# Logits of an attention step on two row groups of TensorE, and ScalarE's last turned tile ahead of a norm

## The chip, the cores and the metric

One core of one Trainium2 chip runs the whole program. The metric is the device time of one execution in microseconds; the kernel before was run three times. One further execution was taken with the hardware profiler, and all rows below come from it.

## The reference

x is 2048 x 128 in f32, adj is 2048 x 2048. Four layers follow each other, each of the form x = x + layer(relu(layernorm(x)), adj): two normalized graph layers, a mixture layer, an attention layer (below), and a last product with weights made from adj. The change lies in the attention layer:

```python
R = (S + eye); R = R / R.sum(-1, keepdims=True)          # S is adj
Xf = Xa = X; Z = 0
for n in range(2):
    q = Xa @ W1.T @ W2.T                                  # 2048 x 64
    k = Xa @ W3.T                                         # 2048 x 64
    probs = softmax(q @ k.T)                              # the logits: 2048 x 2048
    A = probs kept up to a mass of 0.9 per row, renormalized   # top-p
    Xf = R @ Xf
    Xa = A @ Xa
    Z = Z + Xf @ U1[n].T + Xa @ U2[n].T
out = layernorm(X + Z) * ln_g + ln_b
```

The logits contract over 64 entries, half of the 128 partitions of a full matmul.

## The kernel before

The program is written per engine, with counted semaphores between the engines; nothing is reordered by a planner, so each engine runs its list in the order in which it is written. Data lie with 128 rows on the partitions (16 blocks of 128 rows). PSUM is one tensor `ps` of 8 banks of 512 columns; its halves (columns 0 to 2047 and 2048 to 4095) are used in turn.

The attention layer runs in two steps (`st`), each over 4 groups (`g`) of 4 tiles (`u`); a tile is 128 rows of the 2048 x 2048 matrix. For each tile, in this order: TensorE forms the logits in a half of PSUM, four chunks of 512 columns (line 778); VectorE takes the negated row maximum (`row_max`, line 1156); ScalarE takes the exponential into `ebuf` with its sum (`exps`, line 487). Then VectorE searches the threshold of each row for the whole group: rounds of masked sums (line 1234, with ScalarE taking the fourth tile in lines 514 and 516), then an exact part (lines 1311 and 1324), then the masking (line 1375). The masked tile is turned by TensorE (`turn_a`, line 796), copied to SBUF by ScalarE (`turned`, line 496), multiplied with the node values by TensorE (`mix_a`, line 806) and scaled out by ScalarE (`mixed`, line 504).

In group 0 the tiles u = 0 and 2 use the lower half of PSUM and u = 1 and 3 the upper one (`half`), so tile 2 waits for the exponential of tile 0, and tile 3 for that of tile 1. All later logits use the lower half and wait for the exponential before them. The logits of group g + 1 are formed between the turning and mixing of group g - 1; those of group 1 are formed while group 0 is searched. The search of group 0 can begin only when its four exponentials are done (`begin` waits on `e_ready`).

q and k are kept transposed, in `qT` and `kT`: 64 partitions of `s1`, 2048 columns each. They are formed by TensorE with `wq` (64 columns, itself a product w1a x w2aT, line 744) and `w3aT` as weights: for step 0 at line 754, for step 1 in `projections` (line 852), the first 12 blocks during the search of the last group and the last 4 after it. ScalarE copies them out of PSUM (`copy`, line 385). In step 0, between tile (0,0) and tile (0,1), TensorE forms a sum into `zxf2` (lines 817 and 818), for which it waits on `z_xf1` (VectorE, line 1143); VectorE adds it at lines 1388 and 1389, and tile (0,1) waits for that. In step 1, between tile (0,3) and tile (1,0), TensorE forms `zxa1` (line 826), once the four exponentials are done.

The weights of the layer are loaded by SyncE's queue (`load`, line 258), in order, seven loads on the semaphore `w3_in`, as soon as the layer's input is ready (`x2`); the matmul that forms `wq` waits for all of them. ScalarE copies `wq` out of PSUM ahead of the square root of the norm `ln4` (`root`, line 371).

The end of step 1: ScalarE's list is turned(3,0), turned(3,1), mixed(3,0), the scaling of norm ln5 (12 blocks, `scaled`, line 379), turned(3,2), mixed(3,1), the scaling of norm ln6 (12 blocks), turned(3,3), mixed(3,2), mixed(3,3). VectorE computes the variances of both norms for the first 12 blocks. Then TensorE turns the last blocks (line 882) and the normalized ones (line 888), forms the messages (line 900) and the product of the last layer (line 919), whose weight tiles SyncE loads as parts of `big` come free (`last_at` gives the place of each).

Of the kernel before, what the change touches and what calls it, by code (L numbers as in the profile page):

```python
# [44 lines left out]
def gnn_kernel(nc, t, out):  # L45
    with ExitStack() as ctx:
# [68 lines left out]

        w1a = wbuf[0:DA, 0:D]
        w2aT = wbuf[0:DA, 128:192]
        w3aT = wbuf[:, 192:256]
        wq = wbuf[:, 256:320]
        u1T = wbuf[:, 320:576].rearrange("p (s c) -> p s c", s=STEPS)  # L120
        u2T = wbuf[:, 576:832].rearrange("p (s c) -> p s c", s=STEPS)
        xfT = arena[:, 0:N]
        rawT = arena[:, N:2 * N]
        lng, lnb = wbuf[:, 832:960], wbuf[:, 960:1088]
        qT, kT = s1[0:DA, 0:N], s1[0:DA, N:2 * N]
        att = big[:, :, :, :].rearrange("p a b c -> p (a b c)").bitcast(F32)

        dist = att.rearrange("p (b n) -> p b n", b=NB)
# [127 lines left out]
        def _(sp):  # L256
# [60 lines left out]
            sp.wait_ge(sg("x2"), 1)  # L317
            load(w1a, t["L2_W1"], "w3_in")
            load(w2aT, t["L2_W2T"], "w3_in")
            load(w3aT, t["L2_W3T"], "w3_in")  # L320
            load(u1T, t["U1T"].rearrange("s p c -> p s c"), "w3_in")
            load(u2T, t["U2T"].rearrange("s p c -> p s c"), "w3_in")
            load(lng, t["ln_g"].partition_broadcast(P), "w3_in")
# [44 lines left out]
        def _(act):  # L368
# [92 lines left out]
            for c in range(NCH):  # L461
                bank = slice(c * CH, (c + 1) * CH)
                act.wait_ge(sg("raw3"), c + 1)
                nc.scalar.activation(s1[:, bank], ps[:, bank], ACT.Relu).then_inc(sg("raw3_out"), 1)
            copy(wq, ps[:, 7 * CH:7 * CH + DA], "wq")
            root("ln4")
            make_weights("raw4")
            act.wait_ge(*stored(ahead["raw3"][0][-1]))
# [1 line left out]
                copy(rawT[:, c * CH:(c + 1) * CH], ps[:, c * CH:(c + 1) * CH], "raw4", c + 1)  # L470
            copy(tail, ps[:, 0:N], "xaT")
            act.wait_ge(*stored(ahead["raw4"][0][-1]))
            copy(qT, ps[0:DA, 0:N], "qT")
            copy(kT, ps[0:DA, 0:N], "kT")
            copy(xfT, ps[:, N:2 * N], "xf1T")
            make_weights("raw5")
            copy(rawT, ps[:, 0:N], "raw5", NCH)
            for st in range(STEPS):
                xT = (pb, pa)[st]

                def exps(g, u):
                    n = st * NB + g * GRP + u
                    act.wait_ge(sg("rowmax"), n + 1)
                    if g >= 2:
                        act.wait_ge(sg("a_turned"), n - 2 * GRP + 1)
                    o = half(g, u)
                    nc.scalar.activation(ebuf[:, g % 2, u, :], ps[:, o:o + N], ACT.Exp, bias=negmax[:, g % 2, u:u + 1],  # L487
                                         accum_out=zsum[:, g % 2, u:u + 1]).then_inc(sg("e_ready"), 1)

                def turned(g, u):  # L490
                    n = st * NB + g * GRP + u
                    act.wait_ge(sg("a_turned"), n + 1)
                    if n >= 2:
                        act.wait_ge(sg("ax"), n - 1)
                    o = turned_half(st, g, u)
                    nc.scalar.activation(atT[:, n % 2, :], ps[:, o:o + N], ACT.Copy).then_inc(sg("at_out"), 1)  # L496

                def mixed(g, u):
                    n = st * NB + g * GRP + u
                    act.wait_ge(sg("ax"), n + 1)  # L500
                    if u == 0:
                        act.wait_ge(sg("a_sums"), st * NG + g + 1)
                    o = mixed_at(st, g, u)
                    nc.scalar.activation(xT[:, g * GRP + u, :], ps[:, o:o + D], ACT.Copy,
                                         scale=asum[:, g % 2, u:u + 1]).then_inc(sg("xa_out"), 1)

                def evaluate(g, k):

                    act.wait_ge(sg("candidate"), (st * NG + g) * EVALS + k + 1)
                    relu_and_sign(g, GRP - 1)  # L510

                def relu_and_sign(g, u):
                    e, t = ebuf[:, g % 2, u, :], cand_f[g % 2][:, u:u + 1]
                    nc.scalar.activation(unread_relu, e, ACT.Relu, scale=-1.0, bias=t,  # L514
                                         accum_out=act_relu[:, u:u + 1]).then_inc(sg("act_sums"), 1)
                    nc.scalar.activation(unread_sign, e, ACT.Sign, scale=-1.0, bias=t,  # L516
                                         accum_out=act_sign[:, u:u + 1]).then_inc(sg("act_sums"), 1)

                def evaluate_early(g, k):

                    done = sums_before(st, g) - 2 * GRP * (EARLY - k)
                    act.wait_ge(sg("candidate"), (st * NG + g) * EVALS + k + 1)
                    for u in range(GRP):
                        if u:
                            act.wait_ge(sg("act_sums"), done + 2 * u)
                        relu_and_sign(g, u)

                for u in range(GRP):
                    exps(0, u)
                for g in range(NG):  # L530
                    if g >= 1:
                        turned(g - 1, 0)
                        if g + 1 < NG:
                            exps(g + 1, 0)
                    for k in range(EVALS - early(g)):
                        evaluate(g, k + early(g))
                        if g == 0:
                            exps(1, k)
                            continue
                        mixed(g - 1, k)  # L540
                        turned(g - 1, k + 1)
                        if g + 1 < NG:
                            exps(g + 1, k + 1)
                    if g >= 1:
                        mixed(g - 1, GRP - 1)
                    if g + 1 < NG:
                        for k in range(EARLY):
                            evaluate_early(g + 1, k)
                if st == 0:
                    copy(tail[:, 0:DONE], ps[:, 0:DONE], "x_first")  # L550
                    copy(qT[:, 0:DONE], ps[0:DA, N:N + DONE], "q_first")
                    copy(kT[:, 0:DONE], ps[0:DA, 0:DONE], "k_first")
                else:
                    copy(tail[:, 0:DONE], ps[:, 0:DONE], "x_last")
                    copy(zx2, ps[:, N:N + DONE], "zxa2")
                    turned(NG - 1, 0)
                    turned(NG - 1, 1)
                    mixed(NG - 1, 0)
                    scaled(zb, zb, range(FRONT), "ln5", ACT.Identity)
                    turned(NG - 1, 2)  # L560
                    mixed(NG - 1, 1)
                    scaled(xb, pa, range(FRONT), "ln6", ACT.Relu)
                    turned(NG - 1, 3)
                    mixed(NG - 1, 2)
                    mixed(NG - 1, 3)
                    continue
                turned(NG - 1, 0)
                for u in range(GRP):
                    if u + 1 < GRP:
                        turned(NG - 1, u + 1)  # L570
                    mixed(NG - 1, u)
                if st == 0:
                    copy(tail[:, DONE:N], ps[:, 0:CH], "x_rest")
                    copy(qT[:, DONE:N], ps[0:DA, N:N + CH], "q_rest")
                    copy(kT[:, DONE:N], ps[0:DA, N + CH:N + 2 * CH], "k_rest")

            copy(tail[:, DONE:N], ps[:, 0:CH], "x_end")
            for c in range(3):
# [9 lines left out]
        def _(pe):  # L588
# [150 lines left out]
            product(zb, "raw3", first=False)  # L739
            turn_back(blocks(s1[:, 0:N]), "raw3", "prod3")  # L740

            pe.wait_ge(sg("w3_in"), 16 * 7)
            pe.wait_ge(sg("x2"), 1)
            nc.tensor.matmul(ps[:, 7 * CH:7 * CH + DA], w1a, w2aT, start=True, stop=True).then_inc(sg("wq"), 1)
            pe.wait_ge(sg("h2"), 1)
            product(pa, "raw4")
            pe.wait_ge(sg("wq_out"), 1)
            turn_back(blocks(rawT), "raw4", "prod4")

            turn(pa, 0, "xaT")  # L750
            pe.wait_ge(sg("xaT_out"), 1)
            for w, name in ((wq, "qT"), (w3aT, "kT")):
                for c in range(NCH):
                    mm = nc.tensor.matmul(ps[0:DA, c * CH:(c + 1) * CH], w, tail[:, c * CH:(c + 1) * CH],
                                          start=True, stop=True)
                mm.then_inc(sg(name), 1)
                pe.wait_ge(sg(name + "_out"), 1)
# [9 lines left out]
            for st in range(STEPS):  # L767
                xa, xT = ((pa, pb), (pb, pa))[st]

                def logits(g, u):  # L770
                    n = st * NB + g * GRP + u
                    if g == 0 and u >= 2:
                        pe.wait_ge(sg("e_ready"), n - 1)
                    if g:
                        pe.wait_ge(sg("e_ready"), n)
                    for c in range(NCH):
                        o = half(g, u) + c * CH
                        mm = nc.tensor.matmul(ps[:, o:o + CH], qT[:, (g * GRP + u) * P:(g * GRP + u + 1) * P],  # L778
                                              kT[:, c * CH:(c + 1) * CH], start=True, stop=True)
                    mm.then_inc(sg("logits"), 1)  # L780

                def turn_a(g, u):
                    n = st * NB + g * GRP + u
# [59 lines left out]
                def projections(b0, cols, q0, k0, name):  # L843
# [5 lines left out]
                    for w, o, which in ((wq, q0, "q"), (w3aT, k0, "k")):  # L849
                        for c in range(cols // CH):  # L850
                            at = b0 * P + c * CH
                            mm = nc.tensor.matmul(ps[0:DA, o + c * CH:o + (c + 1) * CH], w, tail[:, at:at + CH],
                                                  start=True, stop=True)
                        mm.then_inc(sg(which + name), 1)
                    pe.wait_ge(sg("q" + name + "_out"), 1)
# [75 lines left out]
        def _(dve):  # L931
# [219 lines left out]

            def row_max(st, g, u):

                dve.wait_ge(sg("logits"), st * NB + g * GRP + u + 1)
                o = half(g, u)
                v.tensor_reduce(negmax[:, g % 2, u:u + 1], ps[:, o:o + N], AX_X, ALU.max,  # L1156
                                negate=True).then_inc(sg("rowmax"), 1)
# [333 lines left out]
```

## Time and profile before

| | us |
|---|---|
| the three runs | 1477.03, 1481.36, 1488.88 |
| their median | 1481.36 |
| the profiled execution, its own time | 1488.41 |
| its span on the core | 1486.3 |
| VectorE busy | 1091.4 (73%) |
| TensorE matmuls busy | 975.2 (66%) |
| TensorE weight loads busy (beside matmuls) | 577.5 (39%) |
| ScalarE busy | 576.6 (39%) |

VectorE's busy tenths in 40 slices of the span (9 is 90% or more), and the clock that TensorE was granted, in tenths of full speed:

```
DVE  7699983265787685463899999994489999989620
PEclk9989889958979889996557768688655778677799
```

Times in the rows are microseconds from the start of the span. PE is TensorE's matmuls, PEld its weight loads, DVE is VectorE, ACT is ScalarE, SP is SyncE. A row of a timeline gives the start, the duration, the engine, the line, the operation with the tensor written and those read, the number of instructions merged, and in brackets how long the engine had been idle before and what ended that.

### The profile page before, as it was taken

Reading aid. Unit: us, or ns where it says so; the run is one execution under the profiler, and the core shown is the slowest. Engines: PE = TensorE matmul, PEld = TensorE weight load, DVE = VectorE, ACT = ScalarE, POOL = GpSimd, SP = SyncE. Lnnn points to the kernel's source line nnn. Section 1 sums busy time; section 2 is a strip of 40 time slices with the busy share of each in tenths; the row PEclk is TensorE's granted clock in tenths of the full one; section 3 lists DMA queues with packets and bytes.
Section 4 is the critical chain, followed back from the end, with each engine's and each line's share of the span. In section 5 each row is a group of like instructions: output and inputs, shape, how many; then the busy total and the mean of one; then the engine's idle time right before and its main releaser. Section 6 shows DMA issues by size and latency. Waiting matters only on the chain.

```text
span 1486.3 us, 12317 instructions
## 1 busy us (share of the span) xinstructions
PE 975.2 (66%) x3752; PEld 577.5 (39%) x3752; DVE 1091.4 (73%) x2100; ACT 576.6 (39%) x636; POOL 0.9 (0%) x9
## 2 busy tenths in 40 slices
PE   2678768727669688998635646366862746453698
PEld 1233454322224234444214444356420625343664
DVE  7699983265787685463899999994489999989620
ACT  3500100003345564541464646442344564732510
POOL 0000000000000000000000000000000000000000
PEclk9989889958979889996557768688655778677799
DMA  6765000380002212120000000000000000021521
GB/s 241 275 240 198 23 1 1 128 352 1 0 0 85 98 57 85 53 83 34 0 0 1 1 1 1 1 1 1 4 0 0 1 1 1 1 72 42 227 85 29
DMA packets 18678, 89.97 MB, mean 61 GB/s; under 512 B 2400, under 2 KB 7744, under 8 KB 8256
## 3 DMA queue, kind: packets, MB, share of 16 engines
q1 hardware_dynamic: 18624, 89.31, 15.9%
q8 instruction: 26, 0.43, 0.1%
q14 instruction: 28, 0.23, 0.1%
HBM read 71.48 MB, written 17.83 MB: 60 GB/s over the span
## 4 chain that ended last, share of the span: by engine, by line
DVE 52%; PE 25%; issue 7%; ACT 6%; DVEq 6%; DMA 3%; SPq 0%; ACTq 0%
DVE matrix_parts L1234 10%; DVE matrix_parts L1324 5%; PE ps L778 5%; DVE matrix_parts L1311 4%; PE ps L615 4%; PE ps L919 4%; DVE matrix_parts L1156 3%; PE ps L606 3%; DVE matrix_parts L1375 3%; PE ps L806 3%; DVE zb L1114 3%; DVE s L1036 2%; DVEq L1123 2%; DVE arena L990 2%; DMA arena<-in_adj 2%
## 5 line engine op out<-in xcount | busy, mean ns | idle before, releaser
L796 PE MATMUL ps<-ident,matrix_parts 128*128 128x128 f32 x512 | 79.4, 322 | 208.1 <-DVE matrix_parts L1375 166.5
L778 PE MATMUL ps<-s 64*128 64x512 f32 x256 | 169.3, 822 | 54.1 <-ACT matrix_parts L487 45.4
L1234 DVE SCALAR_TENSOR_TENSOR matrix_parts<-matrix_parts 128x2048 f16<-128x2048 f32 x78 | 179.3, 2349 | 2.8 <-issue 0.8
L796 PEld LDWEIGHTS ps<-ident,matrix_parts 128*128 128x128 f32 x512 | 71.6, 169 | 225.2 <-issue 117.8
L496 ACT ACTIVATE matrix_parts<-ps 128x2048 f32<-128x2048 f32 x32 | 59.9, 1875 | 179.5 <-PE ps L796 179.5
L778 PEld LDWEIGHTS ps<-s 64*128 64x128 f32 x256 | 62.2, 253 | 146.5 <-issue 75.1
L514 ACT ACTIVATE matrix_parts<-matrix_parts 128x2048 f16<-128x2048 f32 x50 | 100.1, 2002 | 48.0 <-DVE matrix_parts L1184 23.7
L1156 DVE TENSOR_REDUCE matrix_parts<-ps 128x1 f32<-128x2048 f32 x32 | 73.2, 2289 | 56.8 <-PE ps L778 56.5
L606 PE MATMUL ps<-matrix_parts,s 128*128 (+1 forms) x384 | 91.2, 396 | 20.0 <-DVE matrix_parts L1040 15.1
L487 ACT ACTIVATE matrix_parts<-ps,matrix_parts 128x2048 f32<-128x2048 f32 x32 | 62.9, 1965 | 106.5 <-DVE matrix_parts L1156 106.5
L385 ACT ACTIVATE arena<-ps 128x512 f32<-128x512 f32 (+3 forms) x22 | 23.8, 1101 | 199.6 <-PE ps L649 93.3
L516 ACT ACTIVATE matrix_parts<-matrix_parts 128x2048 f16<-128x2048 f32 x50 | 99.3, 1987 | 0.0
L806 PE MATMUL ps<-pb,matrix_parts 128*128 128x128 f32 x512 | 79.1, 328 | 28.7 <-ACT matrix_parts L496 28.7
L806 PE MATMUL ps<-pa,matrix_parts 128*128 128x128 f32 x512 | 76.6, 321 | 23.8 <-ACT matrix_parts L496 23.8
L806 PEld LDWEIGHTS ps<-pb,matrix_parts 128*128 128x128 f32 x512 | 76.5, 241 | 32.2 <-ACT matrix_parts L496 32.2
L728 PE MATMUL ps<-arena,pb 128*128 128x512 f32 x128 | 68.3, 684 | 29.0 <-DVE zb L1114 28.5
L1324 DVE MAX8 matrix_parts<-matrix_parts 128x8 f32<-128x256 f32 x256 | 85.9, 409 | 0.9 <-issue 0.4
L806 PEld LDWEIGHTS ps<-pa,matrix_parts 128*128 128x128 f32 x512 | 74.0, 234 | 27.1 <-ACT matrix_parts L496 27.1
L1375 DVE SCALAR_TENSOR_TENSOR matrix_parts<-matrix_parts 128x2048 f32<-128x2048 f32 x32 | 73.3, 2347 | 4.9 <-issue 4.9
L1311 DVE SCALAR_TENSOR_TENSOR matrix_parts<-matrix_parts 128x2048 f32<-128x2048 f32 x32 | 74.3, 2341 | 1.0 <-issue 0.4
L606 PEld LDWEIGHTS ps<-matrix_parts,s 128*128 (+1 forms) x384 | 38.5, 101 | 71.6 <-issue 27.2
L615 PE MATMUL ps<-matrix_parts,pa 128*128 128x512 f32 x128 | 57.6, 613 | 7.8 <-DVE marker L1132 7.8
(287 smaller groups left out, 1549.9 us busy)
## 6 DMA issues: line engine op xcount, KB each, us to landing
arena<-in_adj SPq DMA_DIRECT2D x32, 1024.0 KB, 4.8
matrix_parts<-in_adjT SPq DMA_DIRECT2D x16, 1024.0 KB, 7.2
matrix_parts<-layer_weights SPq DMA_DIRECT2D x16, 1024.0 KB, 5.4
layer_weights<-arena SPq DMA_DIRECT2D x8, 1024.0 KB, 3.8
layer_weights<-zb SPq DMA_DIRECT2D x5, 1024.0 KB, 3.8
layer_weights<-s SPq DMA_DIRECT2D x3, 1024.0 KB, 3.8
arena<-in_W SPq DMA_DIRECT2D x1, 1024.0 KB, 9.9
out<-zb SPq DMA_DIRECT2D x4, 256.0 KB, 2.8
```

The source lines that it names most:

```text
L514: nc.scalar.activation(unread_relu, e, ACT.Relu, scale=-1.0, bias=t, accum_out=act_relu[:, u:u + 1]).then_inc(sg("act_sums"), 1)
L516: nc.scalar.activation(unread_sign, e, ACT.Sign, scale=-1.0, bias=t, accum_out=act_sign[:, u:u + 1]).then_inc(sg("act_sums"), 1)
L606: mm = nc.tensor.matmul(ps[:, c * CH:(c + 1) * CH], pair[:, w, j, :], big[:, a, j, c * CH:(c + 1) * CH], start=first and n == 0, stop=last ...
L615: mm = nc.tensor.matmul(ps[:, c * CH:(c + 1) * CH], vec[:, j, :], dist[:, j, c * CH:(c + 1) * CH], start=first and j == 0, stop=j == NB - 1)
L778: mm = nc.tensor.matmul(ps[:, o:o + CH], qT[:, (g * GRP + u) * P:(g * GRP + u + 1) * P], kT[:, c * CH:(c + 1) * CH], start=True, stop=True)
L796: mm = nc.tensor.transpose(ps[:, o:o + P], ebuf[:, g % 2, u, j * P:(j + 1) * P], ident[:, :])
L806: mm = nc.tensor.matmul(ps[:, o:o + D], atT[:, n % 2, j * P:(j + 1) * P], xa[:, j, :], start=(j == 0), stop=(j == NB - 1))
L1156: v.tensor_reduce(negmax[:, g % 2, u:u + 1], ps[:, o:o + N], AX_X, ALU.max, negate=True).then_inc(sg("rowmax"), 1)
L1234: v.scalar_tensor_tensor(out=unread[u], in0=e, scalar=cand_f[p][:, u:u + 1], in1=e, op0=ALU.is_gt, op1=ALU.mult, accum_out=mass[p][:, u:u ...
L1311: v.scalar_tensor_tensor(out=junk[u % 3], in0=e, scalar=cand_f[p][:, u:u + 1], in1=e, op0=ALU.is_le, op1=ALU.mult, accum_out=mass[p][:, u: ...
L1324: ins = v.max(seg_top[:, u, q, :], junk[u % 3][:, q * (N // SEG):(q + 1) * (N // SEG)])
L1375: v.scalar_tensor_tensor(out=e, in0=e, scalar=cut[:, u:u + 1], in1=e, op0=ALU.is_ge, op1=ALU.mult, accum_out=asum[:, g % 2, u:u + 1]).then ...
```

## The change

q and k get a second copy on partitions 64 to 127: the weights `wq` and `w3aT` become 128 columns wide (each the same 64 columns twice) in tensors of their own, so the projections write 128 partitions. W3T is loaded twice, and wq is copied out of PSUM twice. In the logits, chunk c then reads q and k from partitions 0 to 63 for even c and from 64 to 127 for odd c. The last two chunks both add to the semaphore `logits`, and VectorE waits for twice the count. In ScalarE's list at the end of step 1, turned(3,3) and mixed(3,2) come ahead of the scaling of ln6.

```diff
-        w3aT = wbuf[:, 192:256]
-        wq = wbuf[:, 256:320]
+        wq, w3aT = sb("wq", [P, 2 * DA])[:, :], sb("wk", [P, 2 * DA])[:, :]
...
-        qT, kT = s1[0:DA, 0:N], s1[0:DA, N:2 * N]
+        qT, kT = s1[:, 0:N], s1[:, N:2 * N]
...
-            load(w3aT, t["L2_W3T"], "w3_in")
+            load(w3aT[:, 0:DA], t["L2_W3T"], "w3_in")
+            load(w3aT[:, DA:2 * DA], t["L2_W3T"], "w3_in")
...
-            copy(wq, ps[:, 7 * CH:7 * CH + DA], "wq")
+            copy(wq[:, 0:DA], ps[:, 7 * CH:7 * CH + DA], "wq")
+            copy(wq[:, DA:2 * DA], ps[:, 7 * CH:7 * CH + DA], "wq")
...
-            copy(qT, ps[0:DA, 0:N], "qT")
-            copy(kT, ps[0:DA, 0:N], "kT")
+            copy(qT, ps[:, 0:N], "qT")
+            copy(kT, ps[:, 0:N], "kT")
...
                     turned(NG - 1, 2)
                     mixed(NG - 1, 1)
-                    scaled(xb, pa, range(FRONT), "ln6", ACT.Relu)
                     turned(NG - 1, 3)
                     mixed(NG - 1, 2)
+                    scaled(xb, pa, range(FRONT), "ln6", ACT.Relu)
                     mixed(NG - 1, 3)
...
-            pe.wait_ge(sg("w3_in"), 16 * 7)
+            pe.wait_ge(sg("w3_in"), 16 * 8)
...
-            pe.wait_ge(sg("wq_out"), 1)
+            pe.wait_ge(sg("wq_out"), 2)
...
-                    mm = nc.tensor.matmul(ps[0:DA, c * CH:(c + 1) * CH], w, tail[:, c * CH:(c + 1) * CH],
+                    mm = nc.tensor.matmul(ps[:, c * CH:(c + 1) * CH], w, tail[:, c * CH:(c + 1) * CH],
...
-                        mm = nc.tensor.matmul(ps[:, o:o + CH], qT[:, (g * GRP + u) * P:(g * GRP + u + 1) * P],
-                                              kT[:, c * CH:(c + 1) * CH], start=True, stop=True)
-                    mm.then_inc(sg("logits"), 1)
+                        rows = slice(c % 2 * DA, c % 2 * DA + DA)
+                        mm = nc.tensor.matmul(ps[:, o:o + CH], qT[rows, (g * GRP + u) * P:(g * GRP + u + 1) * P],
+                                              kT[rows, c * CH:(c + 1) * CH], start=True, stop=True)
+                        if c >= NCH - 2:
+                            mm.then_inc(sg("logits"), 1)
...
-                dve.wait_ge(sg("logits"), st * NB + g * GRP + u + 1)
+                dve.wait_ge(sg("logits"), 2 * (st * NB + g * GRP + u + 1))
```

The projections of step 1 (line 852) and ScalarE's copies of them change in the same way: `ps[0:DA, ...]` becomes `ps[:, ...]`.

## Rows read from the trace of the kernel before

**Rows 1.** The page's part 4: the chain that ended last, by engine.

```profile
DVE 52%; PE 25%; issue 7%; ACT 6%; DVEq 6%; DMA 3%; SPq 0%; ACTq 0%
```

**Rows 2.** The page's part 5, line 778: busy us, mean ns, idle before.

```profile
L778 PE MATMUL ps<-s 64*128 64x512 f32 x256 | 169.3, 822 | 54.1 <-ACT matrix_parts L487 45.4
```

**Rows 3.** Waits between engines: us in total, times, longest us.

```profile
DVE matrix_parts L1156 <- PE ps L778: 56.5, 9, 26.3
```

**Rows 4.** Timeline of VectorE, both steps.

```profile
670.00 2.29 DVE L1143 TENSOR_TENSOR zb<-pa,ps 128x2048 f32<-128x2048 f32 x1 [3.95 <-DMA layer_weights<-zb]
...
707.11 2.29 DVE L1156 TENSOR_REDUCE matrix_parts<-ps 128x1 f32<-128x2048 f32 x1 [4.54 <-PE ps L778]
...
743.47 2.29 DVE L1156 TENSOR_REDUCE matrix_parts<-ps 128x1 f32<-128x2048 f32 x1
...
1065.54 2.29 DVE L1156 TENSOR_REDUCE matrix_parts<-ps 128x1 f32<-128x2048 f32 x1 [4.54 <-PE ps L778]
...
1079.91 2.29 DVE L1156 TENSOR_REDUCE matrix_parts<-ps 128x1 f32<-128x2048 f32 x1 [1.56 <-PE ps L778]
...
1195.38 2.29 DVE L1156 TENSOR_REDUCE matrix_parts<-ps 128x1 f32<-128x2048 f32 x1 [0.68 <-PE ps L778]
```

**Rows 5.** Stretches: us, busy us (instructions) by engine, granted clock, DMA share, GB/s.

```profile
672.00:682.00 10.00, 9.52 (x65) 8.67 (x64) 3.24 (x6) 2.06 (x2) 0.00 (x0) 0.81 0.21 88
686.00:708.00 22.00, 20.84 (x24) 7.82 (x24) 5.65 (x4) 4.12 (x4) 0.00 (x0) 0.50 0.00 0
1043.00:1047.00 4.00, 3.73 (x9) 1.79 (x10) 0.00 (x0) 0.12 (x1) 0.00 (x0) 1.00 0.15 37
1051.00:1066.00 15.00, 14.02 (x16) 5.18 (x16) 4.45 (x3) 4.54 (x6) 0.00 (x0) 0.51 0.00 0
```

**Rows 6.** The chain, start of step 0: start us, us, what.

```profile
665.54 7.19 PE ps L778 x8
...
686.23 20.86 PE ps L778 x24
...
709.44 2.07 ACT matrix_parts L487 x2
```

**Rows 7.** Timeline of TensorE, group 1 and start of step 1.

```profile
736.24 7.19 PE L778 MATMUL ps<-s 64*128 64x512 f32 x8 [4.77 <-ACT matrix_parts L487]
...
1043.27 7.10 PE L778 MATMUL ps<-s 64*128 64x512 f32 x16 [0.77 <-ACT s L385]
...
1069.97 6.27 PE L826 MATMUL ps<-wbuf,arena 128*128 128x128 f32 x32 [4.47 <-ACT matrix_parts L487]
1076.17 3.70 PE L778 MATMUL ps<-s 64*128 64x512 f32 x8
```

**Rows 8.** The chain in order of time, the layer's start.

```profile
509.48 0.59 SPq L258
...
516.35 0.22 ACT wbuf L385
...
592.83 5.36 PE ps L754 x8
```

**Rows 9.** Timeline of ScalarE, end of step 1.

```profile
1398.32 0.35 ACT L504 ACTIVATE pa<-ps,matrix_parts 128x128 f32<-128x128 f32 x1
1403.60 0.21 ACT L371 ACTIVATE lnstd<-lnvar 128x12 f32<-128x12 f32 x1 [4.93 <-DVE lnvar L1414]
1404.32 4.72 ACT L379 ACTIVATE pa<-residual,lnshift,lninv 128x128 f32<-128x128 f32 x12 [0.50 <-DVE lnshift L1418]
1408.95 1.85 ACT L496 ACTIVATE matrix_parts<-ps 128x2048 f32<-128x2048 f32 x1
```

**Rows 10.** Timeline of TensorE, end of step 1.

```profile
1401.26 4.47 PE L806 MATMUL ps<-pb,matrix_parts 128*128 128x128 f32 x32
1410.85 6.48 PE L806 MATMUL ps<-pb,matrix_parts 128*128 128x128 f32 x32 [5.13 <-ACT matrix_parts L496]
...
1423.17 20.77 PE L919 MATMUL ps<-matrix_parts,zb 128*128 128x512 f32 x48
```

More of the change, by code:

```diff
@@ L550, in _ @@
                     copy(tail[:, 0:DONE], ps[:, 0:DONE], "x_first")
-                    copy(qT[:, 0:DONE], ps[0:DA, N:N + DONE], "q_first")
-                    copy(kT[:, 0:DONE], ps[0:DA, 0:DONE], "k_first")
+                    copy(qT[:, 0:DONE], ps[:, N:N + DONE], "q_first")
+                    copy(kT[:, 0:DONE], ps[:, 0:DONE], "k_first")
                 else:
@@ L573, in _ @@
                     copy(tail[:, DONE:N], ps[:, 0:CH], "x_rest")
-                    copy(qT[:, DONE:N], ps[0:DA, N:N + CH], "q_rest")
-                    copy(kT[:, DONE:N], ps[0:DA, N + CH:N + 2 * CH], "k_rest")
+                    copy(qT[:, DONE:N], ps[:, N:N + CH], "q_rest")
+                    copy(kT[:, DONE:N], ps[:, N + CH:N + 2 * CH], "k_rest")
             copy(tail[:, DONE:N], ps[:, 0:CH], "x_end")
@@ L851, in projections @@
                             at = b0 * P + c * CH
-                            mm = nc.tensor.matmul(ps[0:DA, o + c * CH:o + (c + 1) * CH], w, tail[:, at:at + CH],
+                            mm = nc.tensor.matmul(ps[:, o + c * CH:o + (c + 1) * CH], w, tail[:, at:at + CH],
                                                   start=True, stop=True)
```

## The prediction

> **What bounds the kernel now.** I read the chain of the page first, then its costliest groups, then the waits between engines, and only then the timelines of the stretches that these name. The chain is half VectorE's [rows 1]: mostly the top-p search of the two attention steps, which runs almost without a pause (the two runs of nines in VectorE's busy tenths). The changed matmuls, line 778, hold 5% of the chain. They are 256 MATMULs for 128 calls (32 tiles of 128 rows, four chunks each): every f32 chunk is two passes, each with a weight load [rows 2]. So their price is not 169.3 us but the part for which VectorE waits: nine waits before the row maximum, 56.5 us, the longest 26.3 us [rows 3]. That longest one is the hand-over between the steps; only the tile at its end, 1043.27 to 1046.9 [rows 7], is line 778's. Seven more lie in the start of the two steps, the last, 0.68 us, in the middle of step 1 [rows 4].
>
> **The unit.** At the low clock (0.50 granted from 686 to 708 us [rows 5]) 24 passes took 20.86 us, 0.869 each [rows 6]; a lone tile of eight took 7.19, so its tail is 7.19 - 8 x 0.869 = 0.24 us. At the full clock (1.00 from 1043 to 1047 us [rows 5]) two tiles took 7.10 and one 3.70 [rows 7]: 0.425 a pass, tail 0.30. From a tile's end to the end of its exponential are 2.29 + 2.07 us and 0.06 of hand-over, 4.42 us [rows 4, 6].
>
> **Logits: what alternating row groups can take away.** No row shows two matmuls in different row groups. The bounds are no overlap (8 passes a tile) and full overlap (4). I take 5: the two passes of a chunk stay in one row group and in order, so the second pass of chunk c can run beside the first of chunk c+1, and the first and the last pass run alone: five slots for a lone tile, four more for a tile that follows at once. A lone tile then takes 5 x 0.869 + 0.24 = 4.59 us (low) or 2.43 (full); a following one adds 3.47 or 1.70.
>
> The Trainium skill, TensorE: Matmul & The Clock Gate, Part 3 (packing small matmuls), says that matmuls in distinct row groups run at the same time, start some 4 ns apart and finish in program order, and gives 3.07 times for four 32-row tiles. By its span model a pair would cost one slot, four slots a tile, and the two starts below would give some 3 us more than I take. No run here shows it.
>
> *Step 0.* Tile (0,0), 665.54 to 672.73 [rows 6], hides little: the sum that follows on TensorE also waits for VectorE's L1143, which waited for a store until 670.00 and ended at 672.29 [rows 4]. So 0.4 us, with -0.5 to +2 for the clock of the work behind it. Tiles (0,1) to (0,3) start at 686.23, and the search begins when the last exponential is out, 20.86 + 4.42 = 25.28 us later. Now (0,3) needs the half of PSUM that (0,1) held, so the new chain is tile, 4.42, tile, 4.42 (tile (0,2) fits in between): 18.0 us at the low clock, 13.7 at the full. Gain 7.3 to 11.6. The clock: in 20.84 us of these matmuls it stayed at 0.50, while the 128-row matmuls from 672.66 on had it at 1.00 before their end (mean 0.81 [rows 5]). Whether it rises in the new form no row shows; I take **8.5**, nearer the low-clock end, as these tiles' own row is at that level.
>
> *Step 1.* Tiles (0,0) and (0,1) ran at the full clock from 1043.27 [rows 7], (0,2) and (0,3) at 0.51 from 1051.48 [rows 5]; the last exponential was out at 1065.50 + 4.42 = 1069.92, 26.65 after the start. Now: (0,0) ends at 2.43, its exponential at 6.85, which frees the half for (0,2); at the low clock (0,2) ends at 11.44, (0,3) at 14.91, its exponential at 19.33: gain 7.3. At the full clock the two row maxima follow each other and the end is 16.0: gain 10.6. I take **8.5** again. Then the tile (1,0), 3.70 us behind the projection of line 826, kept VectorE waiting for 1.56 us [rows 4, 7]; 1.27 us less leaves 0.3: gain **1.3** (0 to 1.6).
>
> *The rest.* Group 1's tiles end just ahead of their use (736.24 + 7.19 = 743.43 against a row maximum at 743.47 [rows 4, 7]); no wait, so no gain. In the later groups one wait of 0.68 us at 1195.38 [rows 4] goes: **0.7**. All other saved time of TensorE lies under the search: nothing. The second semaphore increment costs nothing there.
>
> **Projections on 128 columns.** The same count of passes, of the same 512 columns; weight loads lie beside the matmuls, and the copies to s1 have the same length per partition: 0. The second of the first pair took 5.36 us where 3.70 is the full-clock price of eight passes [rows 7, 8]; if the clock stays up in the new form, up to 1.7 us are gained, on the path. I take 0.
>
> **What is added on the path.** Around 510 us the chain runs through SyncE's issue of the seven step-3 loads, then the wq matmul, ScalarE's copy of wq and the root of the norm [rows 8]. One more load of W3T is one more issue, 0.59 us, ahead of four other loads, for the last of which the wq matmul waits; the second copy of wq is 0.22 us ahead of the root. VectorE's norm and the product behind it wait for both, with their hand-overs **-0.9**. The new count on wq_out is reached long before TensorE asks for it, a whole product later.
>
> **ScalarE's order at the end.** Before, ScalarE finished mixed(3,1) at 1398.67, sat until 1403.60 for the variance of ln6, scaled twelve blocks until 1409 and only then turned tile (3,3) at 1408.95; TensorE stood still for it, and its last mixing ran from 1410.85 to 1417.33 [rows 9, 10]. Now turned(3,3) runs in the idle time, 1401.4 to 1403.3; mixed(3,2) waits for the mixing that ends at 1401.26 + 4.47 = 1405.73 and ends at 1406.1. The root of ln6, queued behind it, is late by 2.5 us: with the same 0.72 to the first block and 4.65 for twelve, they end at 1411.5. The last mixing (3.6 to 6.5 us from 1405.7) is done by 1409.3 to 1412.2, so mixed(3,3) ends near 1411.9 instead of 1417.75: 5.85 us. What is late next is ln6, then TensorE's transposes, messages and the final product (1423.17 before). A pause of up to 2.8 us ahead of the transposes may bring them the low clock, so 3.0 to 5.85; I take **5.0**. SyncE's loads that wait for ax and xa_out are released earlier too; the final product reads those tiles last.
>
> **The sum.** 0.4 + 8.5 + 8.5 + 1.3 + 0.7 + 5.0 - 0.9 = 23.5 us. Against the profiled execution, 1488.41 (its span 1486.3), that is 1464.9. That execution lies 7 us over the median of the runs shown, 1481.36; against the median it is **1458 us**. With all lower ends the gain is -0.5 + 7.3 + 7.3 + 0 + 0.7 + 3.0 - 0.9 = 16.9, with all upper ends 2 + 11.6 + 10.6 + 1.6 + 0.7 + 5.85 + 1.7 - 0.9 = 33: 1448 to 1464, and with the scatter of runs 1446 to 1467.
>
> **Rivals.**
>
> *The row groups don't overlap.* f32 passes may be held one behind the other as now. For it: nothing in the trace shows two at once. Against it: the chunks write to different banks and read different partitions, and with a weight load ahead of every pass a pass already takes 0.425 us, so those loads lie beside matmuls. Then only ScalarE's order and the additions count: 5.0 - 0.9 = 4.1, 1477 us (1474 to 1480).
>
> *Every change of row group empties the array.* A pass lasts 0.822 us on average, but the 256 take only 169.3 / 256 = 0.661 of the engine each [rows 2]: 0.16 is hidden by the next, and with four changes a tile this is 0.64 us (at the low clock, with more hidden, I allow 1.4). It strikes seven tiles on the path, six of group 1 that have no slack (the row of 736.24), and some twelve in the middle groups, where the wait at 1195.38 shows that TensorE is just in time: 25 x 0.64 to 1.4 = 16 to 35 us, less 4.1: 1493 to 1512, middle 1502. It makes the kernel slower by 1% from (4.1 + 14.8) / 25 = 0.76 us a tile on. Against it: line 778 follows line 826's 128-row matmuls without a gap (1069.97 + 6.27 = 1076.24 against a start at 1076.17 [rows 7]), a larger change of shape.
>
> The Trainium skill, TensorEngine Tiling (Array Packing), Key Properties, says that changing the tiling mode drains the engine, changing only the tile does not. By that rule this rival is excluded; the row at 1076.17 shows no drain even for a change of mode.
>
> *ScalarE's order brings nothing* (ln6 late by as much as the mixing is early): 1463 us, inside the likeliest case's range.
>
> **How the numbers follow.** Overlap as above 0.68, no overlap 0.22, emptying 0.10. A measurement of this kernel tells 1%, 14.8 us, from no change. The likeliest case is faster by more than that but for 0.02; the emptying is slower by more but for 0.02: faster 0.66, same 0.26, slower 0.08. The range takes the likeliest case and the no-overlap case up to 1478: 1446 to 1478.
>
> **What would show it.** Line 778 in step 0's start: 5 passes' worth (4.6 us or less) a lone tile, busy time near 110 us instead of 169; unchanged under the first rival, over 7.8 under the second. VectorE's waits on it fall from 56.5 us to about 40. W3T is issued twice, and the root of ln4 comes 0.9 us later against x2. ScalarE's L496 for tile (3,3) stands ahead of the second L371 of the end, and the final product starts 5 us earlier against the last masking. The forecast is wrong if a tile keeps its eight slots, or if the search's rounds become longer.

## The result and the profile after

The changed kernel takes 1457.74 us (median of 4 runs, 1454.00 to 1461.45) against 1483.92 (4 runs, 1477.03 to 1488.88) for the kernel before: ratio 0.9837, with a 95% interval of 0.9806 to 0.9868. The ratio is an estimate from all runs and need not be the quotient of the two medians (0.9824). That is 1.6% faster, beyond the 1% that this measurement can tell from no change. The forecast was 1458.0 us, 23.5 below the median of 1481.36 then on record; between the medians here lie 26.2 us.

The profiled execution took 1461.31 us, its span is 1459.1; before, 1488.41 and 1486.3. In the code after, line 778 has become 780, 826 is 829, 817 and 818 are 820 and 821, 1143 is 1146, 1156 is 1159, 1388 is 1391, 806 is 809 and 919 is 922; in e5, e6 and e8 some are one higher still. Part 4 of the page after, the chain by engine, answers to [rows 1]:

```profile
DVE 58%; PE 20%; DVEq 6%; ACT 6%; issue 5%; DMA 4%; SPq 0%; ACTq 0%
```

TensorE's share fell from 25% to 20%. The page's group for line 780 (busy us, mean ns, idle before) answers to [rows 2]:

```profile
L780 PE MATMUL ps<-s 64*128 64x512 f32 x256 | 84.2, 792 | 84.4 <-ACT matrix_parts L488 75.2
```

The count is the same, 256, and the mean time of one nearly so (792 ns for 822); the engine's busy time has halved, 169.3 / 84.2 = 2.01. About two passes are in flight where one was. A part of this factor is a higher clock in step 1, as the rows below show. The waits of the page after (us in total, times, longest) answer to [rows 3]:

```profile
DVE matrix_parts L1159 <- PE ps L780: 34.3, 4, 24.8
```

Of nine waits four are left. The longest is the hand-over between the steps, which ends with the first tile.

TensorE's timeline in step 0 of the kernel after (start us, us) answers to [rows 6]; each x8 is one tile of four chunks:

```profile
664.21 3.79 PE L780 MATMUL ps<-s 64*128 64x512 f32 x8 [3.68 <-ACT arena L385]
671.01 0.79 PE L820 MATMUL ps<-wbuf,arena 128*128 128x128 f32 x2 [3.02 <-DVE zb L1146]
...
685.98 6.01 PE L780 MATMUL ps<-s 64*128 64x512 f32 x16 [4.71 <-DVE zb L1392]
694.35 3.53 PE L780 MATMUL ps<-s 64*128 64x512 f32 x8 [2.35 <-ACT matrix_parts L488]
702.39 3.79 PE L780 MATMUL ps<-s 64*128 64x512 f32 x8 [4.51 <-ACT matrix_parts L488]
```

A lone tile at the low clock takes 3.79 us, not 7.19: (3.79 - 0.24) / 0.869 = 4.1 slots by the prediction's unit, where it took five. From the start of tile (0,1), 685.98, to that of tile (1,0), 702.39, it is 16.41 us; before it was 25.32, from 686.23 [rows 6] to this row of the kernel before:

```profile
711.55 7.19 PE L778 MATMUL ps<-s 64*128 64x512 f32 x8 [4.47 <-ACT matrix_parts L487]
```

The same view for the start of step 1 answers to [rows 7]:

```profile
1034.22 3.70 PE L780 MATMUL ps<-s 64*128 64x512 f32 x16 [0.78 <-ACT s L385]
1040.76 1.99 PE L780 MATMUL ps<-s 64*128 64x512 f32 x8 [2.84 <-ACT matrix_parts L488]
1042.96 1.99 PE L780 MATMUL ps<-s 64*128 64x512 f32 x8 [0.21 <-ACT matrix_parts L488]
1049.46 5.26 PE L829 MATMUL ps<-wbuf,arena 128*128 128x128 f32 x32 [4.51 <-ACT matrix_parts L488]
1054.65 1.99 PE L780 MATMUL ps<-s 64*128 64x512 f32 x8
```

Two tiles take what one took, 3.70 us, and a lone one 1.99: at the same clock a lone tile is shorter by a factor of 1.90 (7.19 / 3.79, low) or 1.86 (3.70 / 1.99, full). Tile (1,0) starts 20.43 us after tile (0,0); before, 32.90 [rows 7]. VectorE's timeline of the kernel after, both steps, answers to [rows 4]:

```profile
668.67 2.29 DVE L1146 TENSOR_TENSOR zb<-pa,ps 128x2048 f32<-128x2048 f32 x1 [3.95 <-DMA layer_weights<-zb]
...
681.31 2.29 DVE L1391 TENSOR_TENSOR pb<-ps,wsum 128x2048 f32<-128x2048 f32 x1 [7.59 <-PE ps L821]
...
1042.82 4.49 DVE L1159 TENSOR_REDUCE matrix_parts<-ps 128x1 f32<-128x2048 f32 x2 [2.01 <-PE ps L780]
...
1057.75 2.29 DVE L1159 TENSOR_REDUCE matrix_parts<-ps 128x1 f32<-128x2048 f32 x1
```

The row maximum of tile (1,0), which waited 1.56 us at 1079.91 [rows 4], now (1057.75) waits for nothing. Stretches of the kernel after, the clock being the number behind the five busy times, answer to [rows 5]:

```profile
671.01:681.31 10.30, 10.26 (x64) 10.07 (x64) 2.51 (x5) 2.06 (x2) 0.00 (x0) 0.71 0.18 74
...
686.00:692.00 6.00, 5.99 (x16) 2.35 (x16) 2.09 (x1) 0.00 (x0) 0.00 (x0) 0.61 0.00 0
...
702.00:706.00 4.00, 3.61 (x8) 1.18 (x8) 3.30 (x13) 2.54 (x5) 0.00 (x0) 0.50 0.00 0
1034.00:1038.00 4.00, 3.70 (x16) 1.67 (x16) 1.67 (x1) 0.08 (x1) 0.00 (x0) 1.00 0.14 37
1040.00:1045.00 5.00, 3.97 (x16) 1.38 (x16) 2.99 (x2) 2.77 (x4) 0.00 (x0) 1.00 0.00 0
```

The first is the sum behind tile (0,0). Step 0's tiles stayed close to the low clock; tiles (0,2) and (0,3) of step 1 had the full one, where before they had 0.51 [rows 5].

The chain of the kernel after at the layer's start answers to [rows 8]:

```profile
506.10 0.55 SPq L257
...
509.41 0.47 SPq L257
...
509.92 3.96 DMA wbuf<-in_ln_b
...
514.65 0.34 ACT wq L385 x2
```

Last, the end of step 1 of the kernel after, ScalarE's timeline, then TensorE's; they answer to [rows 9, 10]:

```profile
1378.65 1.88 ACT L497 ACTIVATE matrix_parts<-ps 128x2048 f32<-128x2048 f32 x1 [2.71 <-PE ps L799]
1383.02 0.37 ACT L505 ACTIVATE pa<-ps,matrix_parts 128x128 f32<-128x128 f32 x1 [2.49 <-PE ps L809]
1383.29 0.20 ACT L371 ACTIVATE lnstd<-lnvar 128x12 f32<-128x12 f32 x1
1383.99 4.73 ACT L379 ACTIVATE pa<-residual,lnshift,lninv 128x128 f32<-128x128 f32 x12 [0.50 <-DVE lnshift L1421]
1388.62 0.35 ACT L505 ACTIVATE pa<-ps,matrix_parts 128x128 f32<-128x128 f32 x1
```

```profile
1389.03 0.66 PE L885 MATMUL ps<-ident,pa 128*128 128x128 f32 x4 [2.47 <-ACT pa L505]
...
1396.04 20.77 PE L922 MATMUL ps<-matrix_parts,zb 128*128 128x512 f32 x48
```

Turned(3,3) (1378.65) stands ahead of the root of ln6 (1383.29), which has no wait of its own: it stands behind mixed(3,2), which waits 2.49 us for TensorE.

Laid side by side by marks that both traces have:

| stretch | before, us | after, us | gain | predicted |
|---|---|---|---|---|
| up to the residual that gives x2, ahead of all changed work | 505.93 | 503.78 | 2.15 | - |
| that residual to the marker behind ln4 | 18.07 | 18.62 | -0.55 | -0.9 |
| marker to L1143/L1146 (projections) | 146.00 | 146.27 | -0.27 | 0 |
| L1143/L1146 to the sum's use at L1388/L1391 (tile (0,0)) | 11.56 | 12.64 | -1.08 | 0.4 |
| that use to the start of tile (0,1) | 4.67 | 4.67 | 0.00 | 0 |
| step 0, start of tile (0,1) to start of tile (1,0) | 25.32 | 16.41 | 8.91 | 8.5 |
| the rest of step 0, to tile (0,0) of step 1 | 331.72 | 331.83 | -0.11 | 0 |
| step 1, tile (0,0) to the projection L826/L829 | 26.70 | 15.24 | 11.46 | 8.5 |
| that projection to the row maximum of tile (1,0) | 9.94 | 8.29 | 1.65 | 1.3 |
| that row maximum to the first masking of the last group | 294.24 | 293.58 | 0.66 | 0.7 |
| that masking to the final product | 49.02 | 44.71 | 4.31 | 5.0 |
| final product to the end | 63.13 | 63.06 | 0.07 | 0 |
| sum | 1486.3 | 1459.1 | 27.2 | 23.5 |

The first row isn't the change's: over the profiled executions of this study that residual starts between 498.25 and 506.17 us. Without it the change brought 25.05 us in these two executions, against 23.5 predicted.

### The profile page after: what moved, and what is told of

Same layout as the page of the kernel before. It is cut to its first block, busy times and chain, and to the rows that moved or that the text cites. A ratio compares the mean times of both kernels' runs of the same rounds, so it can differ in the third digit from the quotient of the medians.

```text
span 1459.1 us, 12319 instructions
## 1 busy us (share of the span) xinstructions
PE 887.2 (61%) x3752; PEld 542.5 (37%) x3752; DVE 1091.1 (75%) x2100; ACT 577.9 (40%) x637; POOL 0.9 (0%) x9
## 4 chain that ended last, share of the span: by engine, by line
DVE 58%; PE 20%; DVEq 6%; ACT 6%; issue 5%; DMA 4%; SPq 0%; ACTq 0%
DVE matrix_parts L1237 12%; DVE matrix_parts L1327 6%; DVE matrix_parts L1314 5%; PE ps L616 4%; DVE matrix_parts L1159 4%; PE ps L922 4%; DVE matrix_parts L1378 3%; PE ps L607 3%; DVE zb L1117 3%; DVE s L1039 3%; DVEq L1126 2%; DVE arena L993 2%; DMA arena<-in_adj 2%; PE ps L809 2%; DVE matrix_parts L1043 2%
## 5 line engine op out<-in xcount | busy, mean ns | idle before, releaser
L780 PE MATMUL ps<-s 64*128 64x512 f32 x256 | 84.2, 792 | 84.4 <-ACT matrix_parts L488 75.2
L1159 DVE TENSOR_REDUCE matrix_parts<-ps 128x1 f32<-128x2048 f32 x32 | 72.9, 2287 | 34.5 <-PE ps L780 34.3
L809 PE MATMUL ps<-pb,matrix_parts 128*128 128x128 f32 x512 | 73.1, 311 | 23.6 <-ACT matrix_parts L497 23.6
L809 PEld LDWEIGHTS ps<-pb,matrix_parts 128*128 128x128 f32 x512 | 70.8, 226 | 27.1 <-ACT matrix_parts L497 27.1
L780 PEld LDWEIGHTS ps<-s 64*128 64x128 f32 x256 | 28.8, 239 | 125.7 <-ACT matrix_parts L488 90.2
```

Source lines behind the costliest of these rows:

```text
L780: mm = nc.tensor.matmul(ps[:, o:o + CH], qT[rows, (g * GRP + u) * P:(g * GRP + u + 1) * P], kT[rows, c * CH:(c + 1) * CH], start=True, sto ...
L809: mm = nc.tensor.matmul(ps[:, o:o + D], atT[:, n % 2, j * P:(j + 1) * P], xa[:, j, :], start=(j == 0), stop=(j == NB - 1))
```

## The experiments

In the first four runs the kernel before took 1480.31 us (median of 23 runs), in the last four, on another chip, 1484.29 (11 runs). Ratios are against the runs of the same chip. x2 is the stretch from the residual to the marker.

**e1_order_alone: the kernel before with ScalarE's new order and nothing else.**

```diff
-                    scaled(xb, pa, range(FRONT), "ln6", ACT.Relu)
                     turned(NG - 1, 3)
                     mixed(NG - 1, 2)
+                    scaled(xb, pa, range(FRONT), "ln6", ACT.Relu)
                     mixed(NG - 1, 3)
```

> Logits as before, only ScalarE's new order at the end. My theory (the order brings 4 to 5 us, the row groups the rest): 4 us faster, ratio 0.997, and from the last masking (line 1375, first instruction) to the final product (line 919) 42 to 45 us where the kernel before took 49.0. The rival, that the end brings nothing by itself (ln6 is late by as much): ratio 1.000 and 49 us. If instead the end were the larger part of the whole gain, the ratio would be near 0.985.

Measured 1478.56 us (12 runs), ratio 0.9977 (0.9954 to 0.9999). The end stretch is 44.57 us, as in the whole change (44.71); step 0's start 25.32, step 1's up to tile (1,0) 32.87, x2 18.11: all as before. The order is worth 4.45 us in its trace (49.02 - 44.57) and 0.2% in the runs, which the interval just tells from nothing.

**e2_groups_alone: the whole change with ScalarE's old order.** The edit is that of e1 taken back from the kernel after.

> Row groups with ScalarE's order as before. My theory: 20 to 22 us faster than before, ratio 0.985 to 0.987; first passes of step 0's tile (0,1) to the end of its last exponential 16.4 us where before took 25.3, the same stretch of step 1 15.2 where before took 26.7, the end 49 us. The rival that the two parts need each other: less than 18 us.

Measured 1465.16 us (6 runs), ratio 0.9869 (0.9832 to 0.9905). Step 0's start 16.40, step 1's 20.43, the end 49.19, x2 18.68. By the ratios the two parts add up within their intervals: 0.0023 + 0.0131 = 0.0154 of the time, some 22.8 us, against 0.0163 (24.1 us) for both together. The runs alone do not exclude the rival of less than 18 us: the ratio makes 19.4 us (14 to 25 by its interval), and the median lies only 15.15 us lower, as these runs scatter from 1455.89 to 1468.21. The trace does: the two starts are those of the whole change, and the end is that of the kernel before.

**e3_additions_alone: q and k on both halves, ScalarE's old order, but all chunks on the lower half.** What the row groups need is paid for and not used.

```diff
-                        rows = slice(c % 2 * DA, c % 2 * DA + DA)
+                        rows = slice(0, DA)
```

> The wide weights, the second load, the second copy and the 128-column projections, but every chunk of the logits reads partitions 0 to 63, and ScalarE's order is as before. My theory: the gain is the running side by side, so this is the kernel before plus 0.5 us on the path around 510 us (from the residual of x2 to the product behind the norm 16.4 us where before took 15.9): ratio 1.000, a lone tile again 7.2 us at the low clock or 3.7 at the full. The rival, that the wide projections keep the clock up and bring a part: ratio 0.995 or less, and the second projection of step 0 at 3.7 instead of 5.4 us.

Measured 1484.56 us (12 runs), ratio 1.0017 (0.9998 to 1.0036). Of its TensorE timeline the second projection of step 0, the start of step 1 and the tile behind L829, and the page's group:

```profile
593.29 5.40 PE L755 MATMUL ps<-arena,wk 128*128 128x512 f32 x8 [2.03 <-ACT s L385]
...
1043.24 7.10 PE L780 MATMUL ps<-s 64*128 64x512 f32 x16 [0.78 <-ACT s L385]
...
1076.14 3.70 PE L780 MATMUL ps<-s 64*128 64x512 f32 x8
```

```profile
L780 PE MATMUL ps<-s 64*128 64x512 f32 x256 | 168.5, 819 | 54.6 <-ACT matrix_parts L488 45.4
```

Every duration of [rows 2, 7] is back, within 0.5%. This kernel and that of e2 differ in the one line, so the halving comes from reading both halves of the partitions, and the wide weights and second copies bring none of it. The projection on 128 columns takes 5.40 us where that on 64 took 5.36 [rows 8]: no price, and no gain from a higher clock either. x2 is 18.65 here, so the -0.55 is the additions'.

**e4_chunks_by_halves: chunks 0 and 1 on the lower half, 2 and 3 on the upper.** The order in the code is then four passes of one row group, and four of the other behind them.

```diff
-                        rows = slice(c % 2 * DA, c % 2 * DA + DA)
+                        rows = slice(c // 2 * DA, c // 2 * DA + DA)
...
-                        if c >= NCH - 2:
+                        if c % 2:
```

> As the changed kernel, but chunks 0 and 1 read the lower partitions and chunks 2 and 3 the upper ones. Theory one, whole chunks are taken up in program order and two run side by side only if they are neighbours in different row groups: chunk 0 alone, 1 beside 2, 3 alone, six slots: 5.5 us a lone tile at the low clock, 2.9 at the full, the kernel some 6 to 8 us slower than the changed one, ratio to before 0.988 to 0.990. Theory two, each row group runs its own list freely: four slots as in the changed kernel, 3.8 or 2.0 us, ratio 0.983. Theory three, single passes are taken up in order (the step that I took in the prediction): seven slots, 6.3 or 3.3 us.

Measured 1455.92 us (6 runs), ratio 0.9825 (0.9794 to 0.9856). Its TensorE timeline, a lone tile at the full clock and one at the low clock in step 0, two tiles and a lone one in step 1:

```profile
692.21 1.99 PE L780 MATMUL ps<-s 64*128 64x512 f32 x8 [2.67 <-ACT matrix_parts L488]
698.73 3.79 PE L780 MATMUL ps<-s 64*128 64x512 f32 x8 [4.52 <-ACT matrix_parts L488]
...
1030.58 3.78 PE L780 MATMUL ps<-s 64*128 64x512 f32 x16 [0.78 <-ACT s L385]
1037.13 1.99 PE L780 MATMUL ps<-s 64*128 64x512 f32 x8 [2.78 <-ACT matrix_parts L488]
```

3.79 and 1.99 us, the same as in alternation. Had the passes started one after the other in the order of the code, the upper group could have begun only beside the last pass of the lower one: 4 + 3 = 7 slots, 7 x 0.869 + 0.24 = 6.3 us. That is the reading on which the prediction's five slots rested, and it falls by 2.5 us in one row. The trace's single records of the tile at 698.73 say the same: the passes start in pairs, 14 ns apart (7 ns in alternation), at 698.73, 699.74, 700.59 and 701.45 us, and the two that add to the semaphore, the fourth and the eighth in the order of the code, are both in the last pair.

**e5_wq_early: the kernel after, with the two weights of the wq matmul on a semaphore of their own.** In the chain above the matmul waits for the last of eight issues and then for that load's 3.96 us, though it reads only two of the eight.

```diff
-            load(w1a, t["L2_W1"], "w3_in")
-            load(w2aT, t["L2_W2T"], "w3_in")
+            load(w1a, t["L2_W1"], "wq_in")
+            load(w2aT, t["L2_W2T"], "wq_in")
...
-            pe.wait_ge(sg("w3_in"), 16 * 8)
+            pe.wait_ge(sg("wq_in"), 16 * 2)
...
             pe.wait_ge(sg("wq_out"), 2)
+            pe.wait_ge(sg("w3_in"), 16 * 6)
```

> The changed kernel, but w1a and w2aT have a semaphore of their own, so the matmul that forms wq waits for these two loads and not for all eight; TensorE waits for the other six before it uses them, behind the product of raw4. If the loads' issues on SyncE lie on the path ahead of the root of ln4, as both traces say, the root comes some 5 us earlier against x2 (the changed kernel: 18.6 us from the start of the residual to the marker behind the norm; here 13.5 to 14.5) and the kernel is 4 to 5 us faster than the changed one, ratio to before 0.980. The rival, that something else is as late (the table load of ScalarE, the weights of raw4): under 1.5 us, ratio 0.983.

Measured 1452.38 us (6 runs), ratio 0.9787 (0.9758 to 0.9816). Its chain at the same place:

```profile
505.94 0.55 SPq L257
...
506.52 1.95 DMA wbuf<-in_L_W2T
...
508.51 0.70 PE ps L745 x2
...
516.99 0.07 DVE marker L1136
```

x2 went from 18.62 to 13.37 us, 5.25 less: six loads that the matmul does not read were on the path only through the shared semaphore. In the runs the interval overlaps with that of the whole change.

**e6_first_tile_one_group: the kernel after, tile (0,0) of step 0 on the lower half only.** It was to bring back the long tile and see whether the pause behind the short one is what costs 1.08 us.

```diff
-                        rows = slice(c % 2 * DA, c % 2 * DA + DA)
+                        at = c % 2 * DA if st or g or u else 0
+                        rows = slice(at, at + DA)
```

> The changed kernel, but the chunks of tile (0,0) of step 0 all read the lower partitions, so that it takes 7.2 us again and ends as z_xf1 comes. In the changed kernel TensorE pauses 3.0 us there and the sum behind (lines 820 and 821) takes 10.3 us until VectorE's line 1391, where the kernel before took 8.9. If the pause cost the clock, this stretch is 8.9 us again and line 1391 starts about 1 us earlier against line 1146: 1 us, too little for the ratio (0.983). If it was chance, the stretch stays near 10.3 us.

Measured 1456.26 us (6 runs), ratio 0.9817 (0.9787 to 0.9846). Its TensorE timeline:

```profile
662.62 7.19 PE L781 MATMUL ps<-s 64*128 64x512 f32 x8 [3.71 <-ACT arena L385]
669.74 0.79 PE L821 MATMUL ps<-wbuf,arena 128*128 128x128 f32 x2
...
1031.33 3.70 PE L781 MATMUL ps<-s 64*128 64x512 f32 x16 [0.78 <-ACT s L385]
1037.87 6.71 PE L781 MATMUL ps<-s 64*128 64x512 f32 x16 [2.84 <-ACT matrix_parts L488]
1049.10 6.26 PE L830 MATMUL ps<-wbuf,arena 128*128 128x128 f32 x32 [4.51 <-ACT matrix_parts L488]
1055.29 1.99 PE L781 MATMUL ps<-s 64*128 64x512 f32 x8
```

The tile is long again and the pause is gone, and the stretch from the store's wait to the sum's use is 12.77 us (667.07 to 679.84), not 11.56. My theory falls: the pause isn't the cause. The sum itself is: from its first matmul to its use it takes 10.10 us here at a mean clock of 0.72. Over the profiled executions it goes by the clock, with the pause or without: 8.81 us at 0.84 (e8), 9.08 at 0.81 (e7), 9.39 at 0.78 (e4), 10.30 at 0.71 (the kernel after), and before 8.90 at 0.83. What decides the clock there is open. The sum's start, on the other hand, follows L1146 by 2.67 us with the long tile (669.74 - 667.07) and by 2.34 with the short one (671.01 - 668.67). Step 1 of this run, whose code is that of the kernel after, also hangs on the clock: tiles (0,2) and (0,3) met 0.57 (1037 to 1045 us) instead of the full clock, took 6.71 us, and tile (1,0) came after 23.96 us instead of 20.43. So 3.53 of step 1's 12.47 us hang on the granted clock of that execution.

**e7_ln6_before_mixed: the kernel after, ln6 put between turned(3,3) and mixed(3,2).**

```diff
                     turned(NG - 1, 3)
-                    mixed(NG - 1, 2)
                     scaled(xb, pa, range(FRONT), "ln6", ACT.Relu)
+                    mixed(NG - 1, 2)
                     mixed(NG - 1, 3)
```

> The changed kernel, but ScalarE scales ln6 right behind turned(3,3), ahead of mixed(3,2): TensorE's last mixing waits only for mixed(3,1), so the root of ln6 no longer waits for the mixing of tile (3,2). If this wait is what holds the end now, ln6 comes 2.5 us earlier, mixed(3,3) follows TensorE's last mixing, and the final product starts 40 to 41 us after the first masking of the last group, where the changed kernel took 44.7: 2 to 4 us in the trace, ratio to before 0.981 to 0.983. If the last mixing itself becomes late (low clock), 42 us or more and 0.983.

Measured 1456.51 us (6 runs), ratio 0.9816 (0.9790 to 0.9841); the runs don't separate it from the change. Its ScalarE and TensorE at the end:

```profile
1368.62 1.88 ACT L497 ACTIVATE matrix_parts<-ps 128x2048 f32<-128x2048 f32 x1 [3.58 <-PE ps L799]
1370.39 0.20 ACT L371 ACTIVATE lnstd<-lnvar 128x12 f32<-128x12 f32 x1
```

```profile
1377.20 0.66 PE L885 MATMUL ps<-ident,pa 128*128 128x128 f32 x4 [0.46 <-ACT pa L505]
...
1382.58 20.77 PE L922 MATMUL ps<-matrix_parts,zb 128*128 128x512 f32 x48
```

The root follows turned(3,3) at once, the pause ahead of the transposes falls from 2.47 to 0.46 us, and the end stretch is 42.07 us against 44.71: 2.6 us in the trace, where the expectation had 40 to 41 us. It is no accident of one execution: with the change's order this stretch took 43.74 to 45.18 us in five traces (the kernel after, e1, e4, e5, e6), with this one 42.07 here and 41.61 in e8.

**e8_wq_early_and_ln6: e5 and e7 together.**

> The two last changes but one together (wq's own semaphore, ln6 ahead of mixed(3,2)) on the changed kernel: 6 to 8 us faster than the changed one, ratio to before 0.978 to 0.980, some 1449 us. If both are covered elsewhere, 0.983.

Measured 1447.03 us (6 runs, 1444.67 to 1452.67), ratio 0.9760 (0.9732 to 0.9787): faster than both kernels and than the 0.978 to 0.980 expected. It is 5.35 us below e5 on the same chip, but the two intervals overlap. x2 is 13.46, step 0's start 14.57, step 1's 20.61, the end 41.61.

## Why the prediction was right, and where it missed

**The bound and the place.** The gains lie at the starts of the steps, at the tile behind the projection, at one wait in the later groups and at the end; the rest of step 0 is equal to 0.11 us with line 780 at half its busy time. So the price of line 778 was its waits, as the prediction took it.

**The step that failed: five slots for a lone tile.** It took the passes as starting in the order of the code, so that the first and the last run alone. The runs show four slots: 3.79 us (low) and 1.99 (full) where the prediction had 4.59 and 2.43, 84.2 us busy where it had near 110, and VectorE waits for 34.3 us where it had about 40. The four slots more for a tile that follows were right (3.70 - 1.99 = 1.71, predicted 1.70). e4 shows why: a pass of one row group does not wait for the passes of the other that stand ahead of it in the code. The Trainium skill, TensorE: Matmul & The Clock Gate, Part 3, had the size right with its span model, and the "some 3 us more" at the two starts came: 8.91 + 11.46 = 20.4 against 17.0, though the clock gave it in part. Its sentence that matmuls start and finish in program order does not fit e4, if the order in the queue is that of the code; the measurement decides.

**Step 0's start, 8.5 against 8.91.** In these two executions the number was near by two misses that cancel. Four slots at the low clock make 3.79 + 4.42 + 3.79 + 4.42 = 16.42 us, and 16.41 was measured; the prediction had 18.0 for that case and added a rise of the clock, of which these stretches show little (0.61, then 0.50). That it stayed near the low clock here is luck: in five of the seven profiled executions with the row groups (e4 to e8) tile (0,3) met the full clock and took 1.99 us (the row at 692.21 in e4), and the stretch took 14.50 to 14.86 us, a gain of 10.5 to 10.8.

**Step 1's start, 8.5 against 11.46.** The term was too small, and above its upper end of 10.6: four slots, and the full clock throughout where the prediction leaned to the low one. In e6's execution, with tiles (0,2) and (0,3) near the low clock, the same stretch took 17.77 us (1031.33 to 1049.10), a gain of 8.93 where the prediction had 7.3 for that case. The other six executions with the row groups had 15.24 to 15.27 us.

**Tile (0,0), 0.4 against -1.08.** Outside its bounds (-0.5 to 2). The part that the shorter tile gives came, 2.66 - 2.34 = 0.32 us by the sum's start behind L1146; the bound for the clock was too narrow: the sum took 10.30 us for 8.90, 1.40 more. e6 shows that it isn't the pause, and e7 and e8, with the same code there, had 9.08 and 8.81 us. The whole stretch took 11.4 us in e7 and 11.2 in e8, against 11.56 before, so the term's sign, too, hangs on the execution.

**Additions, -0.9 against -0.55.** The second issue of W3T took 0.43 us and not 0.59 (both together 1.06), the second copy added 0.12 us and not 0.22 (0.34 for both). e3 confirms the place and the size. **Projections, 0 against -0.27**: one took 5.40 us in e3 for 5.36, and the whole stretch took 144.27 to 146.29 us over the profiled executions, so 0.27 is no price of the change.

**Tile (1,0) and the later groups, 1.3 + 0.7 against 1.65 + 0.66.** Both waits are gone. The first was to keep 0.3 us and kept nothing: the tile took 1.99 us where the prediction had 2.43, and the projection ahead of it came 1.01 us sooner to its end (6.20 against 5.19 us from its start to the tile's), at a mean clock of 0.71 where it had 0.59.

**ScalarE's order, 5.0 against 4.31 (4.45 in e1).** Inside its range (3.0 to 5.85). What came late next is what the prediction named: ln6 behind mixed(3,2), then a pause of 2.47 us ahead of the transposes and a mean clock of 0.76 behind it. e7, with 0.46 us and a clock of 1.00 there, takes 2.6 us of that back.

**The rivals.** No overlap asked for unchanged tiles: refuted by 3.79 against 7.19. Emptying asked for more than 7.8 us a tile: refuted by the same row. For a change of mode, L829's 128-row matmuls end at 1049.46 + 5.26 = 1054.72 and line 780 starts at 1054.65: no gap. The Trainium skill, TensorEngine Tiling (Array Packing), Key Properties, puts a drain at a change of mode and none at a change of tile alone; no gap is seen in this row for the first, and four slots in 3.79 us leave next to no room for the second. ScalarE's order bringing nothing is refuted by e1 and e2 in their traces (44.57 against 49.19 us).

The total was near, 23.5 against 25.05, because too small a step 1 (by 3) stood against too large an end and tile (0,0) (by 2.2). That 1457.74 us lie within 0.3 us of the forecast is luck on top of this: the change brought more than was summed up, and the four runs of the kernel before lie 2.6 us above the median from which the sum was taken.

## What to carry to other kernels

Short contractions that keep half of the rows idle can be halved in time by duplicating the operands on the other half, but count only the places where somebody waits: 85 us less busy time was worth about 19 us here (e2's ratio, 14 to 25 by its interval). Whatever the duplication adds is to be looked up on the path it lies on: one semaphore for eight loads cost more (5.25 us) than the addition itself (0.55). When a term rests on the clock that a stretch will be granted, keep both levels as bounds, since the same code at the start of step 1 gave 20.43 and 23.96 us.

## What the runs showed of the hardware that was not expected

- Pairs of f32 matmuls on 64 rows in different row groups overlap whole: a tile takes four slots for eight passes (3.79 us for 7.19 at the low clock, 1.99 for 3.70 at the full), with alternation and equally with the row groups one behind the other in the code (e4). The 256 passes take 84.2 us in the kernel after and 82.2 in e4 instead of 169.3. The Trainium skill, TensorEngine Tiling (Array Packing), Overview, has up to 2 times for contractions of at most 64; the trace agrees, with 1.90 and 1.86 for a lone tile at equal clock.
- The granted clock of one stretch differs between executions of the same instructions: the sum behind tile (0,0) had 0.71 to 0.84, and the tiles (0,2) and (0,3) of step 1 had 1.00 from 1040 to 1045 us in the kernel after, 0.57 in e6 from 1037 to 1045. What decides it was not found.
